# Spare matmuls, one sine-tanh table set, and a second layer norm folded into the output projection

**Profiler page.** One profiled execution on the slowest core, in us unless ns is written; L12 is line 12 of the kernel. 1 busy time (PEld: TensorE's weight loads), 2 busy tenths in 40 slices (PEclk: granted clock), 3 DMA queues, 4 the chain that ended last, 5 costly groups with the idle time before them and its releaser, 6 DMA issues.

```text
span 262.4 us, 4560 instructions
## 1 busy us (share of the span) xinstructions
PE 232.6 (89%) x1514; PEld 132.1 (50%) x1514; DVE 173.5 (66%) x490; ACT 158.8 (61%) x304; POOL 99.8 (38%) x88
## 2 busy tenths in 40 slices
PE   7088987998785969999999999999999899999992
PEld 5076765784573647754355353533343245454441
DVE  0789668969998667999967998894268313231222
ACT  3739978348669997565472475358445484648360
POOL 2200037635953221038834646534132323251433
PEclk9659997559979799999999999999999999999999
DMA  7570000000000000003600940003920544410002
GB/s 197 134 272 1 4 2 0 0 0 2 0 4 1 0 2 0 2 0 92 155 0 11 237 111 1 0 2 104 220 44 1 142 106 125 118 41 2 0 2 60
DMA packets 15239, 14.42 MB, mean 55 GB/s; under 512 B 8528, under 2 KB 13680, under 8 KB 15088
## 3 DMA queue, kind: packets, MB, share of 16 engines
q1 hardware_dynamic: 14640, 13.66, 20.3%
q10 hardware_dynamic: 576, 0.47, 0.6%
HBM read 12.87 MB, written 1.25 MB: 54 GB/s over the span
## 4 chain that ended last, share of the span: by engine, by line
PE 56%; DVE 20%; ACT 11%; issue 7%; POOL 2%; DMA 1%; POOLq 0%; ACTq 0%; DVEq 0%
PE ps L1165 17%; PE ps L1152 16%; DVE stat L704 2%; PE ps L1069 2%; PE ps L983 2%; PE ps L1080 2%; DVE y L804 2%; ACT arena L523 2%; PE ps L1046 2%; PE ps L972 1%; ACT L609 1%; DVE xn L724 1%; DMA phase<-in_phase 1%; POOL rstd L469 1%; PE ps L1093 1%
## 5 line engine op out<-in xcount | busy, mean ns | idle before, releaser
L654 ACT ACTIVATE arena<-ps,cols 128x768 f32<-128x768 f32 (+1 forms) x80 | 73.1, 991 | 33.8 <-PE ps L1152 31.7
L1152 PE MATMUL ps<-xt,w 64*128 64x384 f32 (+1 forms) x320 | 65.4, 542 | 0.0
L504 POOL TENSOR_TENSOR acc<-acc,scaled 128x384 f32<-128x384 f32 (+1 forms) x35 | 38.8, 1109 | 66.8 <-DVE scaled L900 65.8
L1165 PE MATMUL ps<-arena,w 128*64 128x384 f32 (+1 forms) x320 | 61.9, 533 | 0.0
L900 DVE SCALAR_TENSOR_TENSOR scaled<-ps,b_col,wide 128x384 f32<-128x384 f32 (+1 forms) x35 | 23.2, 668 | 48.1 <-PE ps L1165 47.6
L469 POOL TENSOR_TENSOR rstd<-vare,minus_half 128x6 f32<-128x6 f32 (+1 forms) x15 | 26.3, 1752 | 60.2 <-DVE vare L713 60.2
L1152 PEld LDWEIGHTS ps<-xt,w 64*128 64x128 f32 x320 | 30.1, 186 | 24.6 <-issue 16.4
L1165 PEld LDWEIGHTS ps<-arena,w 128*64 128x64 f32 x320 | 21.6, 136 | 36.7 <-issue 28.1
L492 POOL TENSOR_TENSOR cum<-cum,turn_n 128x544 f32<-128x544 f32 x8 | 11.1, 1384 | 19.1 <-DVE cum L808 19.1
L580 ACT ACTIVATE xt<-ps 128x256 f32<-128x256 f32 (+1 forms) x20 | 6.3, 351 | 10.6 <-PE ps L1003 10.3
L554 ACT ACTIVATE arena<-ps,negmax 72x144 f32<-72x144 f32 x32 | 11.6, 373 | 1.5 <-DVE negmax L765 1.5
(11 more groups left out here) (150 smaller groups left out, 374.3 us busy)
## 6 DMA issues: line engine op xcount, KB each, us to landing
wide<-rows_of SPq DMA_DIRECT2D x24, 192.0 KB, 4.0
wide<-rows_of SPq DMA_DIRECT2D x16, 256.0 KB, 6.1
w<-in_w SPq DMA_DIRECT2D x1, 1024.0 KB, 5.1
out<-res SPq DMA_DIRECT2D x6, 96.0 KB, 1.9
h0s<-in_txt SPq DMA_DIRECT2D x1, 512.0 KB, 5.6
w<-in_w SPq DMA_DIRECT2D x1, 512.0 KB, 5.9
out<-res SPq DMA_DIRECT2D x4, 128.0 KB, 2.3
arena<-in_x_a SPq DMA_DIRECT2D x2, 144.0 KB, 3.6
```

The costliest lines, as they stand in the source:

```text
L504: pool.tensor_tensor(acc[:, g % 2, 0:128 * GW[g]], acc[:, g % 2, 0:128 * GW[g]], scaled[:, i % 2, 0:128 * GW[g]], ALU.add).then_inc(S["acc ...
L654: act.activation(hidden_e[:, i % HIDDEN, 0:2 * n].rearrange("p (h t) -> p h t", h=2), ps[:, b:b + 2, 0:n], ACT.Gelu, bias=col("b1", 2 * e ...
L1152: ins = pe.matmul(ps[:, bank("expert", i) + h, 0:n], w1[r, c:c + 128], xt[r, GC[g]:GC[g] + n], start=True, stop=True)
L1165: ins = pe.matmul(ps[64 * h:64 * h + 64, bank("expert_out", i), 0:n], w2[:, 2 * (i % E) + j, :], hidden_e[:, (2 * i + j) % HIDDEN, n * h:n ...
```

**Old kernel.**

| | us |
|---|---|
| median of three runs | 267.08 (264.52 to 267.56) |
| the profiled execution | 264.15 |
| its span | 262.4 |
| TensorE busy | 232.6 |
| VectorE busy | 173.5 |
| ScalarE busy | 158.8 |
| GpSimd busy | 99.8 |

**Computes.**

```python
feat = conv(x)                                  # (16, 144, 64)
h = softmax(Q K^T / 8) V Wo + bo                # Q, K, V from feat
h = concat(h, txt)                              # (16, 272, 64)
n = ln(h)
kp = tanh(tanh(n Wk1 + bk1) Wk2 + bk2) * pi     # key phase, query phase likewise
content = (cumsum(cos kp * v) cos qp + cumsum(sin kp * v) sin qp).sum / sqrt(32 pos)
position = (cumsum(v2 cos p) cos p + cumsum(v2 sin p) sin p) / sqrt(pos)
w = softmax(relu(n Wg1 + bg1) Wg2 + bg2)
c = w0 * content + w1 * position
h = h + n + (ln(c) * ln_g + ln_b) Wo + bo
n = ln(h)
h = h + sum over the two best experts of share * (gelu(n W1 + b1) W2 + b2)
```

**Modification.**

- *Start and softmax.* `qkv` is split: `qk` (two banks, K evicted by the new ScalarE stage `keys`) and `val`. `tap0:0` and `fold_t` come first on ScalarE, `taps` first on VectorE; `base` and `gate_w` come later, among the softmax stages.
- *Spare matmuls.* `spare:n` in TensorE's list makes the next `take` issue n matmuls of 128 columns on ones into the bank just taken, ahead of the stage's other waits: 3, 3, 5, 2 and 1. To that end every stage takes its banks before it waits for its data.
- *Second norm.* A prepared matrix `ln_wo` = (I - 1/64) diag(ln_g) Wo takes over centring and `ln_g`; `ln_b` Wo goes with `bo` into one row `out_row`. `combine`'s result goes to `norm_s` as it is, `ln2_norm` is gone, and the root is multiplied in when the projection is evicted. The preparation is the stage `ln2_w` on GpSimd (memsets), ScalarE and TensorE.
- All lists and banks are written anew. SyncE's list has `wide:2` ahead of `store:0`.

```diff
 PLAN = {
     "pe": order("""
+qk:0 qk:1 spare:3 scores:0 scores:1 ln2_w:0 qk:2 qk:3 val:0 probs_t:0 val:1 qk:4 scores:2 mix:0 val:2 qk:5
+val:3 val:4 probs_t:1 spare:3 mix:1 scores:3 probs_t:2 qk:6 mix:2 h0_t:0 val:5 spare:5 val:6 probs_t:3
...
+scores:6 mix:5 bias_t:0 scores:7 hidden:0 h0_t:2 values:0 spare:2 xn_t:1 probs_t:6 mix_gate:1 phases:0 mix:6
...
+phases:7 recall:2 recall:3 memory:5 memory:6 recall:4 recall:5 xn2_t:0 values:3 values:4 route:0 expert:0
+memory:7 expert:1 logit_t:0 values:5 expert:2 expert:3 expert:4 combine:1 expert_out:0 expert_out:1 recall:6
+combine:2 recall:7 norm_s:1 expert:5 weights_t:0 attn_out:1 norm_s:2 expert:6 expert_out:2 expert:7 attn_out:2
+expert:8 expert_out:3 expert:9 values:6 values:7 expert:10 expert_out:4 xn2_t:1 expert:11 route:1 expert:12
+expert:13 logit_t:1 expert_out:5 expert_out:6 expert:14 expert:15 spare:1 expert:16 expert_out:7 weights_t:1
...
     "dve": order("""
+taps:0 taps:1 taps:2 taps:3 qkv:0 qkv:1 taps:4 taps:5 scores:0 scores:1 taps:6 qkv:2 probs_n:0 qkv:3 taps:7
+probs_n:1 qkv:4 taps:8 scores:2 base:0 probs_n:2 qkv:5 gate_w:0 scores:3 qkv:6 probs_n:3 ln1_stats:0 scores:4
...
+ln1_norm:4 memory:2 phase_abs:3 phase_abs:4 combine:0 content:5 ln2_stats:0 content:6 content:7 memory:3
+attn_out:0 ln3_stats:0 phase_abs:5 phase_abs:6 streams:2 memory:4 memory:5 gate_p:3 gate_p:4 ln3_norm:0
+memory:6 phase_abs:7 streams:3 streams:4 memory:7 streams:5 route:0 combine:1 route_t:0 combine:2 ln2_stats:1
+ln2_stats:2 attn_out:1 ln3_stats:1 attn_out:2 expert_out:0 expert_out:1 ln3_norm:1 expert_out:2 expert_out:3
...
     "act": order("""
+tap0:0 fold_t:0 tap0:1 tap0:2 keys:0 keys:1 fold:0 ln2_w:0 exps:0 ln2_wc:0 exps:1 keys:2 keys:3 probs_t:0
+val:0 val:1 keys:4 mix:0 val:2 exps:2 keys:5 probs_t:1 base:0 mix:1 probs_t:2 exps:3 h0_t:0 keys:6 mix:2 val:3
...
+            def tables(name):
+                if loaded[0] != name:
+                    act.preload_act_table_set(name)
+                    loaded[0] = name
+            tables(FIRST_TABLES)
...
                 elif stage == "base":
+                    tables("silu_and_others")
...
                 elif stage == "exps":
+                    tables("exp_and_others")
...
                 elif stage == "trig":
+                    tables("silu_and_others")
...
                 elif stage == "norm_s":
-                    act.activation(ns[:, i % 2, 0:128 * GW[i]], ps[:, bank("norm_s", i), 0:128 * GW[i]], ACT.Identity,
-                                   scale=col("ln_g"), bias=col("ln_b")).then_inc(S["ns_sb"], 1)
+                    act.activation(ns[:, i % 2, 0:128 * GW[i]], ps[:, bank("norm_s", i), 0:128 * GW[i]], ACT.Copy)\
+                        .then_inc(S["ns_sb"], 1)
+                elif stage == "ln2_w":
+                    act.wait_ge(ld["attw"], 16)
+                    act.wait_ge(ld["cols"], 16)
+                    act.wait_ge(S["consts"], 1)
+                    act.activation(scaled_wo[:, :], attw[:, 128:256], ACT.Identity, scale=col("ln_g"))
+                    act.activation(ln_b_w[:, :], ones[:, 0:128], ACT.Identity, scale=col("ln_b")).then_inc(S["ln_w"], 1)
+                elif stage == "ln2_wc":
+                    act.wait_ge(S["ln_w_mm"], 1)
+                    act.activation(ln_wo[:, :], ps[:, bank("ln2_w", i), 0:128], ACT.Copy)
+                    act.activation(out_row[:, :], ps[:, bank("ln2_w", i), 128:192], ACT.Copy).then_inc(S["ln_wo"], 1)
...
                 elif stage == "attn_out":
                     n = 64 * nb(i)
                     dve.wait_ge(S["ao_mm"], i + 1)
+                    dve.wait_ge(rstd_ok[1], i + 1)
+                    dve.scalar_tensor_tensor(out=blocks(c2[:, 0:n]), in0=blocks(ps[:, bank("attn_out", i), 0:n]), scalar=8.0,
+                                             in1=spread(rstd[:, 1, i % 2, 0:nb(i)], nb(i)), op0=ALU.mult, op1=ALU.mult)\
+                        .then_inc(S["ao_rd"], 1)
+                    dve.wait_ge(S["ao_rd"], i + 1)
                     dve.wait_ge(S["res_1"], i + 1)
-                    dve.tensor_tensor(res[:, cut(i)], ps[:, bank("attn_out", i), 0:n], res[:, cut(i)], ALU.add).then_inc(S["h1_sb"], 1)
+                    dve.tensor_tensor(res[:, cut(i)], c2[:, 0:n], res[:, cut(i)], ALU.add).then_inc(S["h1_sb"], 1)
...
             def take(bank, read_out, count):
                 if bank in reader:
                     pe.wait_ge(*reader[bank])
                 reader[bank] = (S[read_out], count)
+                for _ in range(spare.pop() if spare else 0):
+                    pe.matmul(ps[:, bank, 0:128], ones[:, 0:128], ones[:, 0:128], start=True, stop=True)
...
                 elif stage == "norm_s":
-                    pe.wait_ge(xn_ok[1], i + 1)
                     take(bank("norm_s", i), "ns_sb", i + 1)
+                    pe.wait_ge(S["comb_sb"], i + 1)
...
+                elif stage == "ln2_w":
+                    take(bank("ln2_w", i), "ln_wo", 1)
+                    pe.wait_ge(S["centre"], 1)
+                    pe.wait_ge(S["ln_w"], 1)
+                    pe.matmul(ps[:, bank("ln2_w", i), 0:128], centre[:, :], scaled_wo[:, :], start=True, stop=True)
+                    pe.matmul(ps[:, bank("ln2_w", i), 128:256], ln_b_w[:, :], attw[:, 128:256], start=True, stop=True)\
+                        .then_inc(S["ln_w_mm"], 1)
```

More of the change, by code:

```diff
@@ L83 @@
 BANKS = {
[L84 to L92, removed]
@@ L113 @@
-    "finish": [(5,), (0,), (1,), (0,), (0,)],
+    "ln2_w": [(4,)],
+    "qk": [(1, 2), (3, 4), (5, 6), (7, 5), (5, 6), (6, 4), (6, 4), (1, 6)],
+    "val": [(4,), (7,), (5,), (7,), (5,), (6,), (3,), (7,)],
+    "scores": [(2,), (0,), (2,), (0,), (4,), (2,), (4,), (2,)],
+    "mix": [(4,), (4,), (2,), (0,), (4,), (1,), (4,), (2,)],
+    "h0_t": [(3,), (7,), (0,), (0,), (2,)],
+    "xn_t": [(1, 0), (0, 0), (2, 3), (7, 0), (1, 2)],
+    "mix_gate": [(0,), (0,), (0,), (7,), (1,)],
+    "gate_z": [(0,), (1,), (0,), (6,), (7,)],
@@ L131 @@
     "pe": order("""
[L132 to L146, removed]
@@ new lines @@
+val:3 val:4 probs_t:1 spare:3 mix:1 scores:3 probs_t:2 qk:6 mix:2 h0_t:0 val:5 spare:5 val:6 probs_t:3
+scores:4 scores:5 mix:3 qk:7 val:7 xn_t:0 h0_t:1 probs_t:4 mix_gate:0 content:0 mix:4 probs_t:5 gate_z:0
+scores:6 mix:5 bias_t:0 scores:7 hidden:0 h0_t:2 values:0 spare:2 xn_t:1 probs_t:6 mix_gate:1 phases:0 mix:6
+probs_t:7 h0_t:3 gate_z:1 content:1 mix:7 content:2 hidden:1 hidden:2 values:1 memory:0 xn_t:2 phases:1
+phases:2 content:3 content:4 mix_gate:2 recall:0 gate_z:2 h0_t:4 memory:1 hidden:3 hidden:4 memory:2 phases:3
@@ new lines @@
+phases:4 recall:1 xn_t:3 xn_t:4 combine:0 content:5 mix_gate:3 memory:3 content:6 norm_s:0 content:7
+mix_gate:4 attn_out:0 hidden:5 hidden:6 hidden:7 phases:5 phases:6 gate_z:3 gate_z:4 memory:4 values:2
+phases:7 recall:2 recall:3 memory:5 memory:6 recall:4 recall:5 xn2_t:0 values:3 values:4 route:0 expert:0
+memory:7 expert:1 logit_t:0 values:5 expert:2 expert:3 expert:4 combine:1 expert_out:0 expert_out:1 recall:6
+combine:2 recall:7 norm_s:1 expert:5 weights_t:0 attn_out:1 norm_s:2 expert:6 expert_out:2 expert:7 attn_out:2
@@ L165 @@
-ln2_stats:0 phase_abs:5 memory:2 ln2_norm:0 memory:3 phase_abs:6 phase_abs:7 memory:4 attn_out:0 ln3_stats:0
-memory:5 ln3_norm:0 memory:6 combine:1 memory:7 ln2_stats:1 route:0 ln2_norm:1 route_t:0 streams:4 streams:5
-attn_out:1 ln3_stats:1 streams:6 expert_out:0 ln3_norm:1 expert_out:1 expert_out:2 gate_p:4 expert_out:3
-expert_out:4 route:1 route_t:1 expert_out:5 expert_out:6 expert_out:7 combine:2 finish:0 streams:7 ln2_stats:2
-combine:3 expert_out:8 ln2_norm:2 expert_out:9 combine:4 ln2_stats:3 ln2_stats:4 attn_out:2 ln2_norm:3
@@ new lines @@
+ln3_stats:2 expert_out:4 streams:6 route:1 expert_out:5 expert_out:6 route_t:1 ln3_norm:2 expert_out:7
+streams:7 combine:3 ln2_stats:3 route:2 attn_out:3 route_t:2 expert_out:8 ln3_stats:3 expert_out:9
+expert_out:10 ln3_norm:3 expert_out:11 expert_out:12 expert_out:13 finish:0 combine:4 ln2_stats:4 route:3
+route_t:3 attn_out:4 ln3_stats:4 expert_out:14 expert_out:15 ln3_norm:4 expert_out:16 expert_out:17
+expert_out:18 expert_out:19 expert_out:20 expert_out:21 route:4 expert_out:22 route_t:4 expert_out:23 finish:1
@@ L176 @@
+expert_out:24 expert_out:25 expert_out:26 finish:2 expert_out:27 expert_out:28 expert_out:29 expert_out:30
+expert_out:31 expert_out:32 expert_out:33 finish:3 expert_out:34 expert_out:35 expert_out:36 expert_out:37
+expert_out:38 expert_out:39 finish:4
 """),
     "act": order("""
[L178 to L179 removed]
@@ new lines @@
+val:0 val:1 keys:4 mix:0 val:2 exps:2 keys:5 probs_t:1 base:0 mix:1 probs_t:2 exps:3 h0_t:0 keys:6 mix:2 val:3
+val:4 val:5 val:6 probs_t:3 exps:4 mix:3 val:7 xn_t:0 exps:5 probs_t:4 gate_h:0 keys:7 h0_t:1 mix:4 probs_t:5
+gate_t:0 bias_t:0 mix:5 exps:6 h0_t:2 exps:7 xn_t:1 hidden:0 probs_t:6 gate_h:1 phases:0 mix:6 probs_t:7
+h0_t:3 gate_t:1 trig:0 hidden:1 mix:7 hidden:2 xn_t:2 phases:1 phases:2 gate_h:2 trig:1 recall:0 h0_t:4
```

(2 more changed lines are left out.)

248 lines of the change are left out of this document (134 added, 114 removed), and 8 rows, old and new, of the table BANKS.

**Forecast.** TensorE bounds the feed-forward phase; gains must come before `expert:0`, where the limit alternates between engines. Terms -7.3 + 2.8 - 3.5 - 1.5 - 5 + 3 = -11.5 give 252.65 or 255.6 us by base; forecast 254, range 246 to 262.

**Effect.** New time over old: 0.945, so faster.

The changed kernel takes 248.83 us (median of 4, 248.56 to 249.81) where the kernel before, run beside it, takes 265.80 (262.71 to 267.56): a ratio of 0.945, 95% interval 0.937 to 0.952. The kernel before moves with TensorE's mean granted clock from one execution to the next (260.6 us at 0.945, 264.6 at 0.933, 271.9 at 0.900), so every ratio is to executions of it made alongside, without the slow ones on either side.

A forecast was written before the change was run, and what follows sets the result against it.

The forecast's parts named there:

- A: Start up to the first exponentials: reordered work lets them begin at 14.1 instead of 21.41 us; -7.3 us.
- B: Softmax stage, up to `h0_t:0`: moved work and table loads return on ScalarE and VectorE; +2.8 us, bounds +1.6 and +4.3.
- C: Half-clock stage, 43.20 to 58.40 us: spare matmuls and denser work hold TensorE's clock; -3.5 us, bounds 0 and -5.
- D: VectorE's stage, 58.40 to 80.16 us: one of its two `streams` moves out; -1.5 us, bounds 0 and -3.
- E: Table loads on ScalarE, mostly 80.16 to 108.54 us: thirteen become five; -5 us, bounds -2 and -7.
- Second layer norm: Two VectorE passes per group go and a second output-projection pass comes; costed at nothing, or -0.6 us a group without cover.
- F: Feed-forward start, from `expert:0`: extra TensorE work and a wait at `expert_out:4` for VectorE's longer list; +3 us together.
- Clock buys nothing: Rival for the half-clock stage: the clock falls anyway or VectorE takes the gain; 257.5 us, chance 0.13.
- Loads stay: Rival for the table loads: the toolchain still loads before tanh and sine despite the named set; 259 us, chance 0.05.
- More waits in the feed-forward phase: Rival: routing and first outputs stand behind VectorE's streams and normalisation, costing +6 to +9; 257 to 261 us, chance 0.10.
- More is won: Rival: TensorE's full-clock work closes up from softmax stage through table loads, terms at far bounds; 246 us, chance 0.07.
- Slower by half clock in the feed-forward phase: Rival: the wait at `expert_out:4` brings half clock into the TensorE-limited feed-forward phase; 272 us, chance 0.05.

**Why the prediction came out as it did.**

The number lies in the range and most of the marks came as forecast; what was off is one size, that of the middle, and the way the terms were added. Alone on the kernel before, with 264 us as the base, the early start costs 2, six spares give 1.5 and the sets 6; the three together give 10, the whole change 15. The parts do not add up as the sum took them to: the start pays nothing where the clock falls behind it. That the sum came out so close is in part luck.

**A, the start (-7.3; measured -6.8).** Right in size and in mechanism: `ln2_w`'s wait for `attw` stands in the timeline with 2.79 us. Wrong in what it is worth by itself: the early start alone gave nothing. The working added A to the sum without asking what TensorE's clock does when the same work is pulled forward, though the earlier trace rows showed half clock after the first long wait.

**B, the softmax stage (+2.8; measured +3.4).** Right in size; `h0_t:0` came 3.3 earlier (4.5 forecast). The clock is part of it, which the working did not have: it is 0.88 in this stretch, and with `attw` early and the clock at 1.00 the stretch takes 15.32 us instead of 16.28, +2.5.

**C, D and E, the middle (-10; measured -15.0).** Right in mechanism, too small in size. C was set at -3.5: without the spares the same stretch takes 62.59 us instead of 59.26, so they are worth 3.3 there (5.0 at the end). E was set at -5, at most -7: with the loads left to the toolchain the stretch takes 68.56 us, 9.3 more for ten loads; for the eight that the change removed that would be 7.4, an estimate in proportion. In the order before, the sets gave about 6 in all; in the execution profiled 5.0 us were won from `trig:2` on, the part that E looked at. The bound "at most 6 to 7 can be won before TensorE or VectorE is in the way" took the other engines' work as it stood, though TensorE's clock was 0.94 there and is 1.00 with the sets named. So the term that was mis-sized as far as the runs tell is E, by some 2.4 us. The other 4 us of the 15.0 are left for D (-1.5), the new order and the fold, and no run splits them.

The figure weighed under C (the Trainium skill, "TensorE: Matmul & The Clock Gate", Part 1: a ramp penalty under 1% of a typical span) is one for the ramp from a cold start. The half clock of this kernel falls in the middle, behind short waits, and taking the spares out costs 2.0%; so the figure does not bear on C, and by it the prediction's "at most -2.6" was no bound. The Trainium skill, "ScalarE: Activation LUTs" (What ACT_TABLE_LOAD costs), gives 2.66 us a switch with its drain; here ten loads more cost 8.5 us in all, 0.85 each, with 0.0 to 0.1 us idle ahead of those in the loop.

**Second layer norm (0).** As a sum of passes it was rightly put near nothing, but that costing looked for the work that hides it in the order before. In the order after, nothing hides it: 25 us when it is put back. The question "what if that cover is gone" was answered with 0.6 us a group and the root's wait, where the answer was a TensorE queue standing for 20 us.

**F, the feed-forward start (+3; measured +3.3).** The size is right, the place only in part. TensorE has 1.8 us more work behind `expert:0` (147.90 against 146.14) and 1.5 more idle. But the longest waits are 1.9 us at `finish:4` for GpSimd's sum (L1208; 1.3 before) and 1.2 at `weights_t:1` for VectorE's routing (L1197; none at that stage before), not 2 at `expert_out:4` (0.5 in all on L1236).

**The rivals.** Clock buys nothing: refuted by the run without spares. Loads stay: five were counted. More waits in the feed-forward phase: not beyond F. More is won: this came true by half, 248.8 lies between the forecast 254 and this case's 246, and just outside the likeliest case's own 249 to 259. Slower by half clock in the feed-forward phase: it did not happen. The unfolded norm shows that a wait there can be followed by a lower clock (0.82 from 120 to 130 us, behind one of 8.4 us); that its 273.97 lies near this rival's 272 is chance, as most of its 25 us are the waits themselves.

**What to carry to other kernels.**

Before moving work forward, ask what TensorE does in the meantime: where its clock falls, a gain elsewhere is paid back in matmuls at half speed, and it shows as "busy" time. Count the matmuls in a stretch beside its busy share, and give TensorE something to do: a handful of spares in the gaps that matter, here two, did as well as spares in five, and the order alone did not hold the clock. A wait on an in-order engine costs what is queued behind it, so an algebraic fold that takes a wait off that queue can be worth far more than the passes it saves.
